# Two bias vectors added by a bf16 matmul on TensorE in place of GpSimd additions, in a fused attention and MLP layer on 8 cores

**Trace summary.** One profiled execution on the slowest core, in us unless ns is written; L12 is line 12 of the kernel. 1 busy time (PEld: TensorE's weight loads), 2 busy tenths in 40 slices (PEclk: granted clock), 3 DMA queues, 4 the chain that ended last, 5 costly groups with the idle time before them and its releaser, 6 DMA issues.

```text
span 252.2 us, 6739 instructions; the slowest of 8 cores (246.8 to 252.2 us)
## 1 busy us (share of the span) xinstructions
PE 236.2 (94%) x2386; PEld 152.5 (60%) x2386; DVE 176.9 (70%) x574; ACT 137.2 (54%) x299; POOL 86.4 (34%) x153
## 2 busy tenths in 40 slices
PE   7599999999999999998999999999999999989980
PEld 7574488664444444474543456458778577879970
DVE  6333789799698988979699708885695821373695
ACT  0204412126575767644767246868788778775620
POOL 8571530043298501105111200793310110265451
PEclk9959999999999999999999999999999999999996
DMA  5996488404364391000000000000002000000002
GB/s 76 235 231 203 150 237 239 132 1 129 125 192 130 60 281 61 1 5 0 3 0 0 6 1 2 3 0 3 3 5 87 0 4 3 3 1 3 3 1 83
DMA packets 8145, 17.02 MB, mean 68 GB/s; under 512 B 1584, under 2 KB 5136, under 8 KB 7888
## 3 DMA queue, kind: packets, MB, share of 16 engines
q1 hardware_dynamic: 7968, 16.59, 23.6%
q10 hardware_dynamic: 144, 0.01, 0.1%
HBM read 12.30 MB, written 4.19 MB: 65 GB/s over the span
## 4 chain that ended last, share of the span: by engine, by line
PE 75%; DVE 6%; issue 6%; DMA 4%; POOL 4%; ACT 3%; POOLq 0%; SPq 0%; DVEq 0%; ACTq 0%
PE bank L1029 13%; PE bank L1011 12%; PE bank L990 11%; PE bank L965 6%; PE bank L1073 5%; PE bank L929 5%; PE bank L1079 5%; PE bank L1047 5%; PE bank L913 4%; DMA early_u<-q_fold 4%; PE bank L976 3%; PE bank L1014 2%; ACT probs L842 2%; PE bank L937 2%; POOL early_x L760 1%
## 5 line engine op out<-in xcount | busy, mean ns | idle before, releaser
L842 ACT ACTIVATE probs<-bank 128x512 f32<-128x512 f32 (+3 forms) x172 | 83.0, 527 | 35.1 <-PE bank L1014 23.9
L1214 DVE CUSTOM_DVE_ANT_0 trash<-bank,mask 128x128 bf16<-128x128 f32 (+3 forms) x128 | 58.6, 484 | 11.1 <-PE bank L990 10.7
L1011 PE MATMUL bank<-slots 112*128 112x128 bf16 (+3 forms) x400 | 55.2, 244 | 1.4 <-ACT probs L842 0.8
L990 PE MATMUL bank<-slots 112*128 112x512 bf16 (+1 forms) x192 | 50.8, 329 | 1.6 <-DVE mx_hi L1214 1.1
L1211 DVE TENSOR_REDUCE mx<-bank 128x1 f32<-128x512 f32 x64 | 44.0, 687 | 6.9 <-PE bank L990 6.3
L1011 PEld LDWEIGHTS bank<-slots 112*128 112x128 bf16 x400 | 30.9, 98 | 23.0 <-ACT probs L842 15.1
L1029 PE MATMUL bank<-probs,vs 128*17 128x128 f32 (+3 forms) x800 | 39.8, 322 | 0.5 <-ACT probs L842 0.5
L990 PEld LDWEIGHTS bank<-slots 112*128 112x128 bf16 x192 | 17.5, 97 | 26.4 <-DVE mx L1211 7.4
L783 POOL TENSOR_SCALAR m_part<-mx 128x4 bf16<-128x4 f32 (+2 forms) x16 | 3.9, 244 | 77.7 <-DVE mx L1222 50.9
L913 PE MATMUL bank<-warm_zero 128*128 128x128 bf16 x398 | 28.6, 232 | 1.6 <-DVE bank L1106 1.6
L913 PEld LDWEIGHTS bank<-warm_zero 128*128 128x128 bf16 x398 | 26.2, 105 | 3.9 <-issue 1.6
(11 more groups left out here) (116 smaller groups left out, 327.5 us busy)
## 6 DMA issues: line engine op xcount, KB each, us to landing
scratch<-early_p SPq DMA_DIRECT2D x8, 384.0 KB, 2.8
slots<-scratch SPq DMA_DIRECT2D x16, 192.0 KB, 3.5
slots<-scratch SPq DMA_DIRECT2D x16, 128.0 KB, 3.3
fc_w<-fc SPq DMA_DIRECT2D x1, 1280.0 KB, 8.7
x<-hidden SPq DMA_DIRECT2D x2, 512.0 KB, 12.2
slots<-scratch SPq DMA_DIRECT2D x16, 64.0 KB, 3.5
early_u<-q_fold SPq DMA_DIRECT2D x2, 432.0 KB, 12.6
early_u<-k_fold SPq DMA_DIRECT2D x2, 432.0 KB, 13.2
```

The source lines that it names most:

```text
L842: act.activation(p[:, u * at_once:(u + 1) * at_once, lo:w], ps[:, :, lo:w], ACT.Exp, scale=SCALE).then_inc(exp_done, 1)
L990: pe.matmul(dst[:, 0:k1 - k0], queries(slice(0, KM), g * HG + hh, i * P, P), keys(slice(0, KM), g * HG + hh, k0, k1 - k0), start=True, sto ...
L1011: last = pe.matmul(dst[:, k * w + lo:(k + 1) * w], keys(slice(0, KM), h, j * P, P), queries(slice(0, KM), h, q0 + lo, w - lo), start=True, ...
L1214: dve.tensor_tensor_reduce(trash[:, k % TRASH, 0:w], a[:, 0:w], mask[:, HALF - w:HALF], 1.0, 3.0 * NEG, ALU.add, ALU.max, dst).then_inc(ro ...
```

**Starting point.**

| quantity | before |
|---|---|
| time, median of 3 runs | 251.11 us |
| lowest and highest run | 250.71, 253.85 us |
| the profiled execution, slowest core (core 7) | 252.2 us |
| spans of the other cores | 246.8 to 250.8 us |
| busy PE, DVE, ACT, POOL | 236.2, 176.9, 137.2, 86.4 us |
| granted TensorE clock, core 7 and the others | 0.976; 0.991 to 0.995 |

**Reference program.**

```python
x   = layernorm(hidden) * ln1_g + ln1_b                # per core: 1024 tokens x 256, 16 heads of 16
Q, K, V = (x @ U @ V_low_rank + b  for q, k, v)         # rank 48 per head
attn = softmax(causal(Q K^T / 4)) V
h    = hidden + attn @ out_U @ out_V + out_b            # out_b: 256 values
x2   = layernorm(h) * ln2_g + ln2_b
y    = h + gelu(x2 @ fc1_U @ fc1_V + fc1_b) @ fc2_U @ fc2_V + fc2_b     # fc2_b: 256 values
z    = layernorm(hidden + y)
out  = layernorm(z + float8_gemm(z) + ffn_bias)
```

**Change tried.**

`add_biases` is gone. `bias_parts`, five small GpSimd instructions on one partition, splits the 512 values of both biases into three bf16 parts that sum to the float32 value, in rows 0, 32 and 64 of a 96-row tile that is otherwise zero. Each of the 8 tiles of the output projection, and each of the 8 of the second MLP product, starts its accumulation with one bf16 matmul of a 96 x 128 tile of ones by these rows (256 columns). VectorE now adds the projection to `x` itself. With this come other numbers in the scheduler: every rank is another one, three assumed durations are changed, and the reload of ScalarE's function table is now followed as a state. So the order of the work differs everywhere, and not only around the biases.

```diff
-MAX_LEAD = (87.086, 15.429, 196.403, -128.8)
-RANK_FIRST = -2568.4
-RANK_SCORES = (-202.218, -154.506, -167.971, -134.556)
-RANK_VALUES = (-114.512, 86.09, -26.831, 7.558)
-RANK_CHAIN, RANK_NORM = 892.151, 335.104
-RANK_FETCH = (-159.36, -629.256)
-MLP_LATE = (-739.828, 2722.244, -129.113, 762.527)
-MLP_LAG = (-1698.279, 32.786, 1591.484, 708.936)
-MLP_STEP = 161.923
-RANK_QK = ((4994.721, -4395.171), (3989.052, -139.269))
-RANK_V = (1520.204, 2922.008)
-RANK_FOLD = (-1772.713, 5077.151)
-RANK_X1, RANK_FOLD_O, RANK_FFN_W = 6924.524, -3454.163, 5899.461
-PATIENCE = {"pe": 47.852, "act": 115.169, "dve": 225.191}
+MAX_LEAD = (2820.9, -1675.7, 3543.6, -43.9)
+RANK_FIRST = -6016.4
+RANK_SCORES = (-573.8, -980.2, -356.6, -1388.1)
+RANK_VALUES = (2277.5, -319.8, -262.3, -67.9)
+RANK_CHAIN, RANK_NORM = 730.0, -164.0
+RANK_FETCH = (-2800.0, -691.1)
+MLP_LATE = (4083.0, 1017.5, -393.3, -1341.4)
+MLP_LAG = (-2248.1, 282.1, 1651.9, 2763.4)
+MLP_STEP = 183.2
+RANK_QK = ((246.4, 3594.7), (-475.7, 1107.1))
+RANK_V = (-2824.9, -3285.9)
+RANK_FOLD = (1570.5, 3194.4)
+RANK_BIAS = 100.0
+RANK_X1, RANK_FOLD_O, RANK_FFN_W = 4403.6, 901.5, 6841.1
+PATIENCE = {"pe": 28.1, "act": 109.0, "dve": 44.9}
...
+DYN_TABLE = True
...
+    step("bias_parts", (), "pool", 5000, RANK_BIAS, ["row"])
...
-        for t in ts:
-            step("add_biases", (t,), "pool", 1520, 10 * c * G + 20,
-                 [("v", (T // 2 - 1,)), ("qk", (1, 1, 1)), ("ln1_apply", (T - 1,)), ("x1_t", (1, C - 1))])
...
-            step("out_proj", (c, pr), "pe", 860 * k, r + 1 * MLP_STEP, [("ctx_t.out", (c, C - 1)), ("fold_o.out", ())], "px")
-            step("out_proj.out", (c, pr), "dve", 80 + 270 * k, r + 1 * MLP_STEP, [("out_proj", (c, pr)), ("add_biases", (ts[-1],))])
+            step("out_proj", (c, pr), "pe", 967 * k, r + 1 * MLP_STEP, [("ctx_t.out", (c, C - 1)), ("fold_o.out", ()), ("bias_parts", ())], "px")
+            step("out_proj.out", (c, pr), "dve", 80 + 270 * k, r + 1 * MLP_STEP, [("out_proj", (c, pr)), ("v", (T // 2 - 1,)), ("qk", (1, 1, 1))])
...
-            step("fc1_v.out", (c, f), "act", 150 + 0.84 * w + TABLE * (f in (0, F - 1) and c < NC - 1), r + 5 * MLP_STEP if f < 1 else -1000,
+            step("fc1_v.out", (c, f), "act", 150 + 0.84 * w , r + 5 * MLP_STEP if f < 1 else -1000,
...
-            step("x2_keep", (t,), "pool" if c in POOL_KEEPS else "dve", 820 if c in POOL_KEEPS else 330, r + 18 * MLP_STEP, [("ln3_pow", (c,))])
+            step("x2_keep", (t,), "pool" if c in POOL_KEEPS else "dve", 1300 if c in POOL_KEEPS else 330, r + 18 * MLP_STEP, [("ln3_pow", (c,))])
...
+        wanted = {"exp": "exp", "fc1_v.out": "gelu", "table": "gelu"}.get(entry[0], table_set)
+        if DYN_TABLE and wanted != table_set:
+            ns += TABLE
+            table_set = wanted
...
+                pool.memset(bias_rows[:, :], 0.0).then_inc(bias_ok, 1)
+                pool.memset(bias_ones[:, :], 1.0).then_inc(bias_ok, 1)
...
-            def add_biases(t):
-
-                need(pool, v_pe, T // 2)
-                need(pool, qk_pe, 8)
-                need(pool, loaded["row"], 16)
-                need(pool, x_loaded[t // TH], 16)
-                pool.tensor_tensor(h_sb[:, t, :], x[:, t, :], ob, ALU.add).then_inc(x_ob, 1)
-                need(pool, ln[1]["norm"], T)
-                need(pool, x_ob, t + 1)
-                pool.tensor_tensor(x[:, t, :], x[:, t, :], b2, ALU.add).then_inc(x_b2, 1)
+            def bias_parts():
+
+                hi, mid, lo = (bias_rows[32 * n:32 * n + 1, :] for n in range(3))
+                whole, rest, middle = row[0:1, D:3 * D], yb[0:1, :, :].rearrange(flat).bitcast(F32), zqt_mem[0:1, 0:2 * D]
+                pool.wait_ge(loaded["row"], 16)
+                pool.wait_ge(bias_ok, 2)
+                pool.tensor_copy(hi, whole).then_inc(bias_ok, 1)
+                pool.wait_ge(bias_ok, 3)
+                pool.tensor_tensor(rest, whole, hi, ALU.subtract).then_inc(bias_ok, 1)
+                pool.wait_ge(bias_ok, 4)
+                pool.tensor_copy(middle, rest).then_inc(bias_ok, 1)
+                pool.tensor_copy(mid, rest).then_inc(bias_ok, 1)
+                pool.wait_ge(bias_ok, 6)
+                pool.tensor_tensor(lo, rest, middle, ALU.subtract).then_inc(bias_ok, 1)
+                pool.wait_ge(bias_ok, 7)
...
-            def pair_product(dst, c, pr, lhs, rhs, n, s):
+            def pair_product(dst, c, pr, lhs, rhs, n, s, bias=None):
                 for k, t in enumerate(pairs(c)[pr]):
                     at = in_chunk(c, t)
+                    if bias is not None:
+                        pe.matmul(dst[:, k * D:(k + 1) * D], bias_ones[:, :], bias, start=True, stop=False)
                     for ch in range(n):
-                        last = pe.matmul(dst[:, k * D:(k + 1) * D], lhs(ch)[:, at * P:(at + 1) * P], rhs(ch), start=(ch == 0), stop=(ch == n - 1))
+                        last = pe.matmul(dst[:, k * D:(k + 1) * D], lhs(ch)[:, at * P:(at + 1) * P], rhs(ch),
+                                         start=(ch == 0 and bias is None), stop=(ch == n - 1))
...
-                dve.tensor_tensor(dst, psum("out_proj", c, pr)[:, 0:dst.shape[1]], dst, ALU.add).then_inc(h_ok, 1)
+                dve.tensor_tensor(dst, psum("out_proj", c, pr)[:, 0:dst.shape[1]], x[:, there, :].rearrange(flat), ALU.add).then_inc(h_ok, 1)
```

More of the change, by code:

```diff
@@ L153 @@
 HOP, TABLE = 130, 1300
+DYN_TABLE = True
 PORT = {"dve": ("ln1_apply", "ln2_apply", "ln3_apply", "ln4_apply", "x2_keep", "quant", "ffn_w", "ffn_sum", "max_join", "quant_p"),
-        "pool": ("qk.lo", "add_biases", "residual", "quant_p", "x2_keep")}
+        "pool": ("qk.lo", "residual", "quant_p", "x2_keep")}
 HOPS = {("act", "pe"): 250, ("dve", "pe"): 215, ("pool", "pe"): 290, ("pe", "act"): 212, ("pe", "dve"): 250, ("pe", "pool"): 300}
@@ L264, in schedule @@
         step("out_norm.out", (b,), "dve", 350 + 100 * n, rank - RANK_NORM, [("out_norm", (b,))])
-    step("table", (), "act", TABLE, 0, [("out_copy", (len(BLOCKS) - 1,))])
+    step("table", (), "act", 210, 0, [("out_copy", (len(BLOCKS) - 1,))])
     for c in range(NC):
@@ L301, in schedule @@
         for pr, pair in enumerate(pairs(c)):
-            step("fc2_v", (c, pr), "pe", 430 * len(pair), r + 13 * MLP_STEP, [("fc2_u.out", (c,))], "px")
+            step("fc2_v", (c, pr), "pe", 537 * len(pair), r + 13 * MLP_STEP, [("fc2_u.out", (c,))], "px")
             step("fc2_v.out", (c, pr), "dve", 80 + 270 * len(pair), r + 13 * MLP_STEP, [("fc2_v", (c, pr)), ("residual", (c,))])
@@ L378, in schedule @@
     keep(1300, free["pe"])
-    gelus = 0
+    gelus, table_set = 0, "exp"
     left = sum(map(len, pending.values()))
@@ L513, in build @@
         vb = row[:, 0:D].rearrange("p (t h e) -> p t h e", t=1, h=H)
-        ob, b2 = row[:, D:2 * D], row[:, 2 * D:3 * D]
         sc = sb("sc", [P, 3])
@@ L521, in build @@
         mask_t = sb("mask_t", [P, P], BF16)
+        bias_rows = sb("bias_rows", [96, 2 * D], BF16)
+        bias_ones = sb("bias_ones", [96, P], BF16)
         half_neg = sb("half_neg", [P, T])
@@ L600, in build @@
         o_copied, o_t, o_rden, ctx_ok = sem("o_copied"), sem("o_t"), sem("o_rden"), sem("ctx_ok")
-        x_ob, x_b2, x_h = sem("x_ob"), sem("x_b2"), sem("x_h")
+        bias_ok, x_h = sem("bias_ok"), sem("x_h")
         ct_pe, ct_sb, op_pe, h_ok = sem("ct_pe"), sem("ct_sb"), sem("op_pe"), sem("h_ok")
@@ L767, in residual @@
                 need(pool, h_ok, th("out_proj", c, len(pairs(c)) - 1))
-                need(pool, x_b2, t1)
                 xc, hc = x[:, t0:t1, :].rearrange(flat), h_sb[:, t0:t1, :].rearrange(flat)
@@ L792, in _ @@
             run(pool, {"max_parts": max_parts, "ln1_pow": power(1), "ln2_pow": power(2), "ln3_pow": power(3), "ln4_pow": power(4),
-                       "qk.lo": qk, "add_biases": add_biases, "residual": residual,
+                       "qk.lo": qk, "bias_parts": bias_parts, "residual": residual,
                        "quant_p": quant_p(pool), "x2_keep": keep_x2(pool)})
@@ L1052, in out_proj @@
                 need(pe, wo_sb, 1)
+                need(pe, bias_ok, 7)
                 need(pe, ct_sb, th("ctx_t", c, C - 1))
-                pair_product(dst, c, pr, lambda ch: of_chunk(ctx_t_mem, c, C)[:, ch, :], lambda ch: wo[:, ch, :], C, op_pe)
+                pair_product(dst, c, pr, lambda ch: of_chunk(ctx_t_mem, c, C)[:, ch, :], lambda ch: wo[:, ch, :], C, op_pe, bias_rows[:, 0:D])
             def x2_t(c, ch):
@@ L1085, in fc2_v @@
                 need(pe, w_sb, c + 1)
-                pair_product(dst, c, pr, lambda ch: w_mem[:, place_of(c)], lambda ch: w2v[:, :], 1, y_pe)
+                pair_product(dst, c, pr, lambda ch: w_mem[:, place_of(c)], lambda ch: w2v[:, :], 1, y_pe, bias_rows[:, D:2 * D])
             def zq_t(c, ch):
@@ L1237, in out_proj @@
                 need(dve, op_pe, th("out_proj", c, pr))
-                need(dve, x_ob, tiles(c)[-1] + 1)
+                need(dve, v_pe, T // 2)
+                need(dve, qk_pe, 8)
```

(2 more changed lines are left out.)

**After the run.** The edit cost 0.54% of the run time.

The changed kernel takes 253.27 us (median of 20 runs), the kernel before 251.95 us in the same session. The ratio is 1.0054 with a 95% interval of 1.0032 to 1.0076: about 1.3 us slower, where 248.3 us was forecast. Ratios and means here leave out the few executions in a slower state, in which as a rule the cores of one die ran longer at a lower granted clock.

The account below looks back on a forecast made before the run. The prediction took TensorE to bound the kernel from about 20 to 220 us. Its sum was 251.1 - 2.6 (GpSimd) + 1.8 (matmuls) - 2.0 (order) = 248.3 us, with 8 in 10 between 244.3 and 252.6 us.

Parts of the forecast that it names:

- The gain from an unburdened GpSimd: Between 67 and 85 us, removing sixteen GpSimd additions (11.6 us) ends up to 7 us of delay; 2 to 3 us gained.
- The price of the matmuls: On TensorE, sixteen added bf16 bias matmuls of 256 columns cost 0.11 us each, 1.8 us in all.
- The gain from the new order: Replaced ranks recover filler time near 38 us, hidden waits and tail: 2 us gained, wide uncertainty of either sign.
- The rival named: Early bias split precedes the first query and key split; first scores up to 5 us later, about 255 us; no separate chance.
- TensorE's busy time: Between 60 and 100 us TensorE shows busy 39.36 of 40 us, with some waiting hidden because matmul ends are modelled.

**Why the prediction was wrong.**

**The outcome and its main cause.** The changed kernel was forecast at 248.3 us and took 253.27 us, 0.5% more than before. The main cause is the sixteen bias matmuls on TensorE, the engine that bounds the kernel. With them alone left out, the changed kernel stood at 0.9973 of the time before, with them at 1.0054, and with each issued twice at 1.0127. By these ratios, each uncertain by 0.2 to 0.4%, sixteen of them cost 1.8 to 2.0 us. Along the path of core 7, which is the time from TensorE's first query product to the end, they cost 1.1 us, and the second sixteen 1.7 us. What they replaced cost next to nothing, and the new order, which came with them, gained 0.6 us on that path, less than they cost.

**The gain from an unburdened GpSimd: this step failed.** The forecast credited 2.6 us for sixteen GpSimd additions of 0.73 us because the chain that ended last ran through several of them. With the additions left out of the kernel before and every order kept, the ratio was 1.001 (0.9972 to 1.0049) and the path 0.4 us shorter. In the new order they were worth nothing on the path: 230.8 us with the biases added by GpSimd, and 230.8 us with no bias added at all. With the additions gone from the old order GpSimd just waited for VectorE's maxima (5.38 us idle ahead of the split of these maxima that the chain pointed at), and that split began 0.8 us sooner, not 7 us. The chain followed one route through a busy queue; it didn't say how much later than its data that route was, and the data were only just there. The waits of the kernel before had said as much: TensorE waited 0.3 us in all for such a split between 60 and 115 us.

**The price of the matmuls: right in kind, and the size within the spread.** 1.8 us were forecast, from 0.11 us each. The trace shows 0.12 us from the start of one to the next matmul, and the runs give 1.1 to 2.0 us for sixteen.

**The gain from the new order: right in sign, too large.** This term failed too. 2.0 us were forecast as an estimate with no wait named for it. With the new order alone, and the biases still on GpSimd, the ratio was 0.9971 (0.9936 to 1.0006) and the path 0.6 us shorter. Up to TensorE's first product with the values this kernel is 1.8 us longer and from there to the last such product 1.6 us shorter, but that is mostly work that changed sides: the old order has 24 of the 32 matmuls of the query and key products ahead of the first value product, the new one all 32. The rest of the path, behind the last value product, is 0.8 us shorter, and that is the gain. A few microseconds of unused time "somewhere" is not a gain until one names the wait that ends.

**The rival named: the five GpSimd instructions that split the biases delay the first scores.** The way to the first value product did grow by 1.7 us, but not for that reason: it is as long (42.0 us) with the biases on GpSimd and no split. These instructions are not harmless in themselves. Put where GpSimd is idle after the second layer-norm power in the old order, they made that way 1.3 us longer, through VectorE: four layer-norm instructions took 2.21 us under them and 1.38 us without them, and TensorE waited 1.3 us for VectorE on every core. Put later in the new order, they cost 1.7 us, and TensorE waited 1.5 us for VectorE's first maxima on every core. The Trainium skill, "SBUF — State Buffer", section "SBUF: two separate sides", says that VectorE and GpSimd share one pair of ports, that VectorE needs it for instructions in a two-port mode or with two SBUF inputs, and that the holder keeps it for its whole instruction. The trace agrees in part: the layer-norm and the float32 tensor_scalar (0.43 to 0.72 us) were slowed, the instruction with a PSUM input was not (0.68 against 0.69 us), and GpSimd's own subtraction took 1.66 us there and 1.15 us in the changed kernel. But a float32 tensor_scalar of VectorE beside GpSimd's layer-norm power kept its 0.43 us in the kernel before.

**TensorE's busy time** was 39.36 of 40 us where the additions lay, and the forecast held that waiting hides in it. Little came back of it: from the first query product to the last value product the new order alone took 203.3 us and the old one 203.1 us. The Trainium skill, "Trainium Kernel Development and Optimization", section "Performance Expectations", calls matmul busy time a bad metric because matmuls are pipelined; the row of 0.28 us behind which the next matmul starts after 0.12 us shows the same.

**What stays open.** The terms measured along the path, 0.6 us from the order and 1.1 us from the matmuls, give a loss of 0.5 us, and the timed loss is 0.8 to 1.9 us. Part of the difference lies in how the executions fall. Those behind the ratio form two groups for both kernels: before, ten near 251.1 us and nine near 252.7 us; after, six near 251.9 us and thirteen near 253.4 us. Group against group the loss is 0.7 to 0.8 us; the rest comes from more executions of the changed kernel in the upper group. The upper group may be the executions in which one core begins late (in one execution the cores began between 15 and 21 us), but that, and whether the change makes it more frequent, is not shown. What shortened the work behind the last value product is open too.

**What to carry to other kernels.**

Moving work from an idle engine to the bounding one needs proof that the idle engine's work delays somebody (here 11.6 us of it were worth 0.4 us): look whether the consumer's data are there before it, not whether the chain runs through it. A matmul added to a full TensorE costs at most what the next matmul's start moves by, here 0.12 us for 256 columns in bf16, and on the path 0.07 to 0.11 us of it were found. A stage's border has to be a point that the new order doesn't move work across, or the stages have to be read as a sum. When a change comes with a new order, price the two apart, by keeping one order literally and changing only the work in it.

**What the runs showed of the hardware beyond what was expected.**

- A GpSimd instruction on a single partition slows VectorE instructions on all 128: four float32 layer-norm instructions went from 1.38 to 2.21 us. A GpSimd subtraction on 1 x 512 values takes 1.15 us, one on 128 x 512 takes 1.16 us; fewer partitions saved nothing here.
- The cores of one chip begin their first query product between 15.3 and 20.8 us after their first instruction, and from there on take the same time within 0.8 us (231.3 to 232.1 us before). In the profiled execution before, the core that began last had the longest span (252.2 us), so two profiled executions can stand the other way round than the medians.
- A bf16 matmul can begin a sum that float32 matmuls go on with, and TensorE shows no wait between them: 0.12 us to the next start.
